# A two-layer transformer with routed experts: first expert slots begin after 52 of 64 tiles are routed

**Profiler page.** One profiled execution on the slowest core, in us unless ns is written; L12 is line 12 of the kernel. 1 busy time (PEld: TensorE's weight loads), 2 busy tenths in 40 slices (PEclk: granted clock), 3 DMA queues, 4 the chain that ended last, 5 costly groups with the idle time before them and its releaser, 6 DMA issues. The chain is left out here.

```text
span 987.5 us, 28464 instructions
## 1 busy us (share of the span) xinstructions
PE 808.6 (82%) x9490; PEld 669.7 (68%) x9490; DVE 637.2 (65%) x2166; ACT 576.6 (58%) x1341; POOL 518.2 (52%) x645
## 2 busy tenths in 40 slices
PE   2799999999999415999994478878858989869997
PEld 1577777777777315999983255555637868759996
DVE  5688889888889352444463499999844555325554
ACT  2698889889887203666663377777756631113332
POOL 5012166566574763444445777777101635716777
PEclk9999999999999557999997699999979989969999
DMA  7011122122125533444333233333140213244441
GB/s 221 23 35 35 29 61 61 56 63 62 57 69 179 161 88 95 131 130 133 138 107 90 64 79 80 83 80 77 32 146 23 104 57 120 107 133 146 137 124 53
DMA packets 73720, 90.58 MB, mean 92 GB/s; under 512 B 24048, under 2 KB 56181, under 8 KB 73104
## 3 DMA queue, kind: packets, MB, share of 16 engines
q1 hardware_dynamic: 53872, 48.91, 17.0%
q0 software_dynamic: 17152, 39.36, 12.0%
q10 hardware_dynamic: 2592, 0.95, 0.5%
HBM read 50.47 MB, written 35.01 MB: 87 GB/s over the span
## 5 line engine op out<-in xcount | busy, mean ns | idle before, releaser
L1184 POOL DMA_INDIRECT f_rows_in<-f_xn_all,f_pos_i x128 | 124.9, 976 | 48.4 <-issue 37.9
L787 POOL DMA_INDIRECT a_got<-f_rows_out,f_pos_i x128 | 123.0, 961 | 42.2 <-issue 35.7
L1582 POOL DMA_INDIRECT out<-f1e_y,f1e_ids x72 | 76.4, 1062 | 43.8 <-DVE f1e_y L1641 27.1
L1184 POOL DMA_INDIRECT f_rows_in<-f1r_xn_all,f_pos_i x64 | 61.4, 960 | 72.0 <-DVEq L1251 30.7
L1590 POOL DMA_DIRECT2D f_rows_out<-f0e_y x80 | 43.9, 548 | 87.4 <-DVE f0e_y L1644 69.8
L394 DVE TENSOR_REDUCE a_mx<-a_ps_s 128x16 f32<-128x1024 f32 x64 | 77.7, 1214 | 14.3 <-PE a_ps_s L617 14.2
L630 PE MATMUL a_ps_t<-ident,a_pr 128*128 128x128 f32 x512 | 77.5, 288 | 10.9 <-ACT a_both L565 5.0
L1694 ACT ACTIVATE f0e_hT<-f0e_ps_h,f0e_w 128x256 f32<-128x256 f32 (+1 forms) x160 | 63.7, 449 | 38.4 <-PE f0e_ps_h L1724 38.4
L1644 DVE TENSOR_TENSOR f0e_y<-f0e_ps_y,f0e_w 128x256 f32<-128x256 f32 (+1 forms) x80 | 31.8, 397 | 80.0 <-PE f0e_ps_y L1734 80.0
L533 ACT ACTIVATE a_prT<-a_ps_t 128x512 f32<-128x512 f32 x128 | 69.5, 594 | 18.2 <-PE a_ps_t L630 18.2
L630 PEld LDWEIGHTS a_ps_t<-ident,a_pr 128*128 128x128 f32 x512 | 56.9, 144 | 33.9 <-ACT a_pr L526 21.4
(11 more groups left out here) (302 smaller groups left out, 2000.5 us busy)
## 6 DMA issues: line engine op xcount, KB each, us to landing
f1e_x<-f_rows_in SPq DMA_DIRECT2D x32, 272.0 KB, 2.8
f0e_x<-f_rows_in SPq DMA_DIRECT2D x64, 128.0 KB, 2.0
f_rows_out<-f0e_y POOLq DMA_DIRECT2D x64, 128.0 KB, 2.0
f_w<-in_f_w SPq DMA_DIRECT2D x16, 257.0 KB
x_sb<-in_x SPq DMA_DIRECT2D x4, 1024.0 KB, 6.4
ctxT<-in_ctxT SPq DMA_DIRECT2D x32, 128.0 KB, 5.6
a_kx<-a_kb SPq DMA_DIRECT2D x128, 32.0 KB
a_ctxT<-in_ctxT SPq DMA_DIRECT2D x32, 128.0 KB
```

What stands on the lines that cost most here:

```text
L787: pool.indirect_dma_start(got[:, n, k, :], None, N.rows_out[0:N.most, :], bass.IndirectOffsetOnAxis(ap=N.pos_i[:, k, t:t + 1], axis=0)).th ...
L1184: pool.indirect_dma_start(N.rows_in, bass.IndirectOffsetOnAxis(ap=N.pos_i[:, k, t:t + 1], axis=0), self.xn_all[:, t, :], None).then_inc(se ...
L1582: pool.indirect_dma_start(rows_of_out, bass.IndirectOffsetOnAxis(ap=ids[:, n, u:u + 1], axis=0), y[:, n, u, :], None, bounds_check=B * S - ...
```

**Timings so far.**

- median of 3 runs: 988.64 us
- profiled execution: 989.01 us, span 987.5 us
- TensorE busy: 808.6 us (82%)
- VectorE busy: 637.2 us (65%)
- ScalarE busy: 576.6 us (58%)
- GpSimd busy: 518.2 us (52%)

**Reference program.**

```python
x = x + attention0(layernorm(x), ctx)          # 16 heads of 8, causal, keys and values from ctx
x = x + moe0(layernorm(x))                     # moe0 itself returns its input plus the experts' result
x = x + attention1(layernorm(x), ctx)          # 2 heads of 64
x = x + moe1(layernorm(x))                     # top 1 of 8 experts (gated) and a shared expert

def moe0(xt):                                  # 16 experts, the best 2 per token, hidden size 256
    probs = softmax(xt @ Wr + br)
    w, idx = top_k(probs, 2)
    w = w / sum(w)
    h = gelu(xt @ W1[e] + b1[e])               # for each chosen expert e
    o = h @ W2[e] + b2[e]
    return xt + sum over the two choices of w * o
```

**Patch.** The attention stage routes and sends tiles 0 to 51 (`EARLY`), and makes a table of the first 36 slots (`KNOWN`) from full pairs of blocks of these tiles alone. The rest, the norm and logits of tiles 60 to 63, choice and rank of tiles 56 to 63, 24 sends, the clearing of the rows behind each region and the table of the other 44 slots, is done between the slots of a new expert stage of its own, `late_routing_and_experts`. Its loops are written out. Results are stored in slot order at fixed places, and each token's result position is worked out in slots 21 to 45 by comparing it with the bounds of three segments per expert. The sum of x and the normed rows moves from the first 64 slots, one in two, to slots 28 to 59, one each. `choose` and `places` treat both choices in one instruction. The function `experts` keeps only the final, gated stage.

```diff
+EARLY = 52
+KNOWN = 36
 def layer0_attention(nc, A, R, N, K):
-    CHUNKS = [8] * 6 + [4] * 4
+    CHUNKS = [8] * 6 + [4] * 2
-    LAST = NG + LATE
+    LAST = NG
...
-            K.clear_tails(sp, R.zeros[:, :, :], N.experts // 2)
+            K.clear_spare(sp, R.zeros[:, :, :])
+            sp.wait_ge(K.cleared, 16)
+            sp.wait_ge(K.ew_loaded, 16 * K.loads)
...
-            for t in range(sent, TILES):
-                K.send(pool, max(c for c in range(len(CHUNKS)) if FIRST[c] <= t), t, t + 1)
-            pool.wait_ge(K.sent, 16 * TILES * N.top)
+            pool.wait_ge(K.sent, 16 * EARLY * N.top)
...
+                if i == NG:
+                    K.early_slots(dve)
+                    dve.sem_inc(slots_done, 1)
...
             passes(body)
-            K.starts(dve)
-            K.slots_by_partition(dve)
-            K.outs_by_partition(dve)
-            dve.sem_inc(slots_done, 1)
+            statistics(NG - 1, 1)
+            aggregate(NG // 2 - 1)
             dve.wait_ge(table_ready, 1)
-            K.keep_slots(dve, ps_s[0:1, 0, 0:3 * P])
+            K.keep_early(dve, ps_s[0:1, 0, 0:2 * P])
...
+    def early_slots(self, dve):
+        E, pair, used = self.N.experts, self.by_partition, self.used
+        ends, found, at = self.ends[:, 0:E], self.found[:, 0:E], pair[:, 0:1]
+        a = self.cumulated(dve, 1)
+        step(dve.tensor_scalar(ends, a[:, 0, :], 2.0, None, ALU.mult),
+             dve.scalar_tensor_tensor(self.bounds[:, :, 1], self.own[:, 0, :], float(SLOT), self.start[:, :], ALU.mult, ALU.add))
+        step(dve.scalar_tensor_tensor(self.offset[:, 0:E], ends, -float(P), self.bounds[:, :, 1], ALU.mult, ALU.add),
+             dve.tensor_scalar(found, ends, self.place[:, 0:1], None, ALU.is_le))
+        step(dve.tensor_reduce(at, found, AX.X, ALU.add))
+        step(dve.scalar_tensor_tensor(found, self.segment[:, 0:E], at, self.offset[:, 0:E], ALU.is_equal, ALU.mult))
+        step(dve.tensor_reduce(used[:, 2:3], found, AX.X, ALU.add))
+        step(dve.tensor_tensor(pair[:, 1:2], used[:, 2:3], self.place_row[:, :], ALU.add))
...
+def late_routing_and_experts(nc, A, R, N, K):
+        # SyncE
+            for i in range(ALL):
+                if i == KNOWN_BODIES:
+                    sp.wait_ge(slots_kept, 2)
+                    sp.wait_ge(K.cleared, 16 * E)
+                    sp.wait_ge(K.sent, 16 * (TILES - EARLY) * N.top)
+                body(i)
+                if i in BLANK_AFTER:
+                    sp.wait_ge(K.tail_ready, 1)
+                    K.blank_rows(sp, mybir.EngineType.SP, R.zeros[:, :, :], BLANK_AFTER[i], BLANK_AFTER[i] + 4)
...
+        # GpSimd
+            for n in range(SENT_FIRST):
+                send(n)
+            for J in range(NS):
+                store(J)
+                if SENT_FIRST + J < (TILES - EARLY) * N.top:
+                    send(SENT_FIRST + J)
+                if FIRST_SUM <= J < FIRST_SUM + GROUPS:
+                    add_norm(J - FIRST_SUM)
...
+        # VectorE, after the bias and the weight copy of slot J
+            def late(J):
+                if J == 1:
+                    K.positions(dve, rank_ps, 0, LAST_CHUNKS[0], CHUNK)
+                if J == 4:
+                    last_logits()
+                if J == 5:
+                    K.choose(dve, LAST_CHUNKS[1], CHUNK)
+                if J == 7:
+                    K.positions(dve, rank_ps, 1, LAST_CHUNKS[1], CHUNK)
+                if J == 8:
+                    K.blocks_of(dve)
+                if J == 10:
+                    K.total = K.cumulated(dve, K.groups)
+                if J == 12:
+                    K.starts(dve, K.total)
+                if J == 14:
+                    K.segments(dve)
+                if J == 15:
+                    K.slots_by_partition(dve)
+                    dve.sem_inc(slots_done, 1)
+                if J == 16:
+                    K.shifts(dve)
+                if J == 19:
+                    dve.wait_ge(table_ready, 1)
+                    K.keep_slots(dve, ps_n[0:1, :, :].rearrange("p a c -> p (a c)"), P, KNOWN, slots_kept)
+                if FIRST_PART <= J < FIRST_PART + 3 * PARTS:
+                    move((J - FIRST_PART) // 3, (J - FIRST_PART) % 3)
...
+            def move(part, step):
+                rows = slice(PART * part, PART * part + PART)
+                at = N.pos[:, :, :].rearrange("p k (t a) -> p (k t) a", a=1)[:, rows].broadcast_to([P, PART, 3 * E])
+                over = lambda t: t[:, :, :].rearrange("p (a e) s -> p a (e s)", a=1).broadcast_to([P, PART, 3 * E])
+                if step == 0:
+                    dve.tensor_tensor(passed_bounds[:, :, :], at, over(K.bounds), ALU.is_ge).then_inc(move_link, 1)
+                if step == 1:
+                    dve.tensor_tensor(passed_bounds[:, :, :], passed_bounds[:, :, :], over(K.turns), ALU.mult).then_inc(move_link, 1)
+                if step == 2:
+                    dve.tensor_reduce(moved[:, rows], passed_bounds[:, :, :], AX.X, ALU.add).then_inc(move_link, 1)
...
+        # TensorE, between the two products of slot J
+            def late(J):
+                if J == 0:
+                    K.rank_matmuls(pe, rank_ps, 0, CHUNK)
+                if J == 2:
+                    pe.wait_ge(K.kept, 2)
+                    for v in range(4):
+                        last = pe.transpose(ps_n[:, v, :], K.xn_all[:, TILES - 4 + v, :], R.ident[:, :])
+                if J == 4:
+                    pe.wait_ge(nT_ready, 1)
+                    pe.wait_ge(K.read, 1)
+                    for v in range(4):
+                        for half in range(2):
+                            tokens = slice(half * S, (half + 1) * S)
+                            last = pe.matmul(ps_l[tokens, v * E:(v + 1) * E], nT[:, v, tokens], wr[:, :], start=True, stop=True)
+                if J == 6:
+                    pe.wait_ge(l_ready, 1)
+                    K.rank_matmuls(pe, rank_ps, 1, CHUNK)
+                if J == 17:
+                    pe.wait_ge(slots_done, 1)
+                    for column in range(2):
+                        last = pe.matmul(ps_n[0:1, column, :], K.by_partition[:, column:column + 1], R.ident[:, :], start=True, stop=True)
```

More of the change, by code:

```diff
@@ L460, in body @@
                         K.places(dve, c, FIRST[c], CHUNKS[c])
-                    if PLACES[c] == i == RANKED[c] and added:
+                        if c == EARLY_CHUNK:
+                            K.early_pairs(dve)
+                    if PLACES[c] == i == RANKED[c]:
                         K.positions(dve, rank_ps, c, FIRST[c], CHUNKS[c])
@@ L1091, in __init__ @@
         if not final:
[L1092 to L1096, removed]
+            self.rows_out = nc.dram_tensor(f"{tag}_rows_out", (self.pairs * SLOT + self.singles * P, C), F32, kind="Internal").ap()
+            self.pos_out = sb("pos_out", [P, top, TILES], I32)
         self.w = sb("w", [P, experts, width])
@@ new lines, in __init__ @@
+        self.segment, self.ends, self.offset, self.found = (sb(n, [P, G * E + 1]) for n in ("segment", "ends", "offset", "found"))
+        self.slot_p, self.place, self.place_row = (sb(n, [P, 1]) for n in ("slot_p", "place", "place_row"))
+        self.used, self.by_partition = sb("used", [P, 4]), sb("by_partition", [P, 2])
+        if not N.final:
+            self.bounds, self.turns = sb("bounds", [P, E, 3]), sb("turns", [P, E, 3])
+        self.ew_loaded, self.ws_loaded = sem("ew_loaded"), sem("ws_loaded")
@@ L1161, in blank_rows, with clear_spare, clear_tails @@
                 queue.dma_start(N.rows_in[bass.ds(row, P), :], blank[:, 0, :]).then_inc(self.cleared, 16)
-    def clear_tails(self, sp, blank, last):
+    def clear_spare(self, sp, blank):
         N = self.N
-        clears = N.experts + 1
         sp.dma_start(N.rows_in[N.spare:, :].rearrange("(p u) c -> p u c", p=P), blank).then_inc(self.cleared, 16)
[L1168 to L1173, removed]
+    def clear_tails(self, sp, blank):
+        self.clear_spare(sp, blank)
+        sp.wait_ge(self.tail_ready, 1)
+        self.blank_rows(sp, mybir.EngineType.SP, blank, 0, self.N.experts)
+        sp.wait_ge(self.cleared, 16 * (self.N.experts + 1))
         sp.wait_ge(self.ew_loaded, 16 * self.loads)
@@ L1246, in places @@
         step, N, tiles = self.step, self.N, slice(first, first + n)
[L1247 to L1250, removed]
+        ranks = self.rank[:, 0:n, :].rearrange("p (a t) e -> p a t e", a=1).broadcast_to([P, N.top, n, N.experts])
+        step(dve, dve.tensor_tensor(self.prod[:, :, 0:n, :], N.hit[:, :, tiles, :], ranks, ALU.mult))
+        step(dve, dve.tensor_reduce(N.pos[:, :, tiles], self.prod[:, :, 0:n, :], AX.X, ALU.add))
+        step(dve, dve.tensor_copy(N.pos_i[:, :, tiles], N.pos[:, :, tiles]))
         dve.sem_inc(self.routed, 1)
@@ L1263, in starts, with keep_early, blocks_of @@
+    def keep_early(self, dve, turned):
+        N = self.N
+        dve.tensor_copy(N.slot_e[0:1, LEAD:LEAD + KNOWN], turned[:, 0:KNOWN])
```

(145 more changed lines are left out.)

348 lines of the change are left out of this document (209 added, 139 removed).

**Predicted.** GpSimd's sends were taken to bound the end of attention, and a busy TensorE the expert stage. Terms -35.7 + 3 + 3 + 4 - 2 gave -28 us, with contention -27, so 962 us, range 951 to 973.

**Effect.** The edit saved 3.8% of the run time.

The changed kernel took 950.66 us (median of 4 runs, 949.52 to 955.35) against 989.34 us of the kernel before beside it, a ratio of 0.9621 with a 95% interval of 0.9584 to 0.9657: 38.7 us shorter by the medians, 37.5 us by the ratio, and 34 to 41 us by its interval. The profiled execution has a span of 947.8 us against 987.5 us.

A forecast was written before the change was run, and what follows sets the result against it.

The forecast's parts named there:

- The start moves up by 35.7 us: Between attention and first expert slot: experts start once tiles 0 to 51 are sent, 374.38 - 338.70 = 35.7 us sooner.
- VectorE's early table: Before the first expert slot: the early slot table, a dozen small VectorE steps, is likely done by the last needed request.
- 8 to 9 us given back in the expert stage: Expert stage: late routing between slots costs 3 + 3 + 4 us, less 2 us, with some contention at the start.
- Moves of positions: From slot 21, 24 slots each get a 768-element VectorE operation, 0.92 us; at 1.86 of 1.9 us some stretch: 4 us.
- Waits between the engines in slots 0 to 19: Expert slots 0 to 19: some 60 VectorE steps of about 0.2 us, with waits between engines, lose 3 us.
- TensorE's added products: Expert stage: the last twelve tiles' transposes, router and rank products add some 3 us on TensorE.
- Contention at the start: Start of the expert stage: some contention, taking the sum from -28 to -27 us.
- GpSimd's store and request in one slot: Expert stage: GpSimd's store plus send, about 1.8 us, just fits in a slot of 1.9 us.
- The removed shift and table load: Position shift at the end of the expert stage and ScalarE's table load fall away: 2 us back.
- The sum, -27 us: Whole kernel: -35.7 + 3 + 3 + 4 - 2 = -28 us, with some contention -27, so 962 us.
- The range of 951 to 973 us: Whole kernel: range around the predicted 962 us; chance of faster by over 0.5% was 0.94.
- The way to a slower kernel: Expert stage: added VectorE work does not overlap, 22 + 12 + 6 us, 40 in all, about 993 us; chance of slower 0.03.

The follow-up runs named there:

- second pair: Kernel before and changed kernel, both unchanged, each profiled once more: 989.27 us (10 runs) and 952.76 us (4 runs).
- second measurement: The changed kernel, unchanged, measured again: 952.76 us (4 runs), ratio to before 0.964 (0.9583 to 0.9697).
- seven profiles: Before twice, before with fused steps, changed kernel twice, without moves, with 24 requests back: 989.34, 989.27, 985.09, 950.66, 952.76, 949.7, 980.28 us.

**Why the prediction was right, and what it mis-sized.**

The main cause of the measured outcome: GpSimd sends the normed rows to the experts' buffer at one request every 1.263 us, and the last 24 requests, 35.7 us with 5.3 us of pauses between them, stood between attention and the first slot of the expert stage (a slot is 256 or 128 rows of one expert). Letting the experts begin when 52 of 64 tiles are sent took them out; the last needed request went out 36.4 us earlier (337.97 instead of 374.38 us) and the first expert matmul started 36.3 us earlier (344.36 instead of 380.70 us). When 24 requests without a use were put back at this place in the changed kernel, it took 980.28 instead of 950.66 us.

- **The start moves up by 35.7 us: right.** It moved by 36.3 us, and by 35.8 us in a second pair of profiles (378.7 to 342.9 us). The estimate counted from the last request of tile 51 to the last of all in the old trace, 35.7 us, and so took the pauses in as well. VectorE's early table was ready 7 us before it was needed.
- **How such requests are to be read.** GpSimd shows 0.95 us for the last request and then waits 2.38 us until the data have landed. The Trainium skill says of requests whose descriptors GpSimd's own processors write (SWDGE) that the profiler's end "is when the last DSP finishes generating descriptors" (Perfetto Trace Analysis, DMA Instruction — SWDGE (GPSIMD)), so the row is the making of the request and not its transfer; the 2.38 us behind the row agree with that.
- **8 to 9 us given back in the expert stage: direction right, size too large.** The prediction had 3 us of products on TensorE, 3 us of waits and 4 us for moves of positions, less 2 us for removed work, and 1 us for contention. By the time from first expert matmul to the second attention's first gather it is 3.4 us (153.92 to 157.35), and 2.8 us in the second pair. This is the step that missed.
  - Moves of positions (24 operations on VectorE that turn each token's buffer position into its result position), 4 us: the mis-sized term. The prediction added mean durations, 514 + 425 + 920 ns, and had VectorE at 1.86 of the 1.9 us of a slot. The durations came out so (494, 425 and 951 ns), but the copy and the move each start 0.07 to 0.10 us before the instruction ahead has ended, so that the means count this time twice: VectorE is busy for about 1.69 of 1.99 us from slot to slot, 8.66 and 8.59 of 10 us, and waits 0.30 us for TensorE. TensorE stayed busy for 10.00 of 10 us. With the moves left out the kernel took 949.7 us and this stage 156.6 us, so they cost 0.8 us at most, and 0.7 us of that is the clock at the stage's start.
  - Waits between the engines in slots 0 to 19, 3 us: TensorE's gaps are 1.66 us in the 20 us in which they lie.
  - TensorE's added products, 3 us: its busy time rose by 3.55 us over the stage (146.45 to 150.00 us), and in the second pair by 1.96 us (147.68 to 149.64), with the same 34 instructions added. The two agree once the clock is taken out: the first 10 us of the stage ran at a mean granted clock of 0.80 and then 0.70 in the first pair, and of 0.67 and then 0.74 in the second, which is 1.0 us more and 0.7 us less. That leaves 2.6 and 2.7 us of added work.
  - Contention at the start, 1 us: no run shows any; in the first pair 1.0 us of this size came from the clock.
  - GpSimd's store and request in one slot, "about 1.8 us": they come every 1.93 to 2.10 us (stores at 374.30, 376.40 and 378.33 us), about as long as a slot, and TensorE has no gap there.
  - The removed shift and table load, 2 us back: at the end of the stage TensorE's idle time in two windows of 10 us is 1.50 + 2.03 = 3.5 us before and 0.19 + 1.05 = 1.2 us after, but the windows do not hold the same slots, so this only agrees in size. The load of ScalarE's table did not fall away: it moved from 382.29 us, behind the first expert matmul, to 340.58 us, ahead of it, and TensorE waits as long for ScalarE's first results in both stages (1.8 us).
- **The sum, -27 us: too small by some 10 us.** Start and stage together make 36.3 - 3.4 = 32.9 us, 33.0 us in the second pair; this is 6 us more than forecast, nearly all of it from the give-back. The first pair of profiles differs by 39.7 us, the second by 36.1 us. The rest, 6.8 and 3.1 us, lies behind the first gather, and the prediction had nothing there. Two parts of it can be told apart. In the shared expert's stage, 4.9 and 1.3 us: with 844 or 845 matrix instructions and 10 us of idle time each, it took 115.8 and 117.0 us in two profiles of before and 110.9 and 115.7 us in two of after, at granted clocks of 0.96, 0.94, 1.00 and 0.96. Two executions of the changed kernel alone differ by 4.8 us there, so this part is the clock of single executions, and luck where it adds to the gain of one pair. The fused routing steps, the one part of the change that reaches this stage, left the time as it was (ratio 1.0004, 0.9978 to 1.0031). Outside this stage, 1.9 and 1.8 us: a difference of this size stands between all profiles of the old and of the new kernels, and about 1 us of it is idle time of TensorE behind the shared expert's stage; its cause was not tested. With it the gain is 34.8 us, inside the interval of 34 to 41 us (and in that of a second measurement, 0.9583 to 0.9697, or 30 to 41 us).
- **The range of 951 to 973 us** ended just above the median of 950.66 us. The give-back had been added up too high, and a gain behind the expert stage had no term.
- **The way to a slower kernel**, added VectorE work that does not overlap with TensorE's (about 993 us), did not come about. VectorE's busy time in the 170 us from the first expert matmul rose by 24 us (74.95 to 99.13 us), while TensorE's idle time from there to the first gather stayed the same: 153.92 - 146.45 = 7.5 us before and 157.35 - 150.00 = 7.4 us after.

**What to carry to other kernels.**

Where two stages are parted by "everything has been sent", look at which part of it the next stage's first work needs: here 36 of 80 slots could be fixed from 52 of 64 tiles, and the rest of the routing fitted between them. Price such a move by the last request that still has to be waited for, in the old trace, pauses included. And price the added work on an engine by whether its results are late, not by how full it gets: VectorE at 8.6 of 10 us beside a TensorE at 10.00 of 10 us cost at most 0.8 us.

**What the runs showed of the hardware.**

TensorE's granted clock differed between executions of one kernel after the same pause. In two executions of the changed kernel TensorE was busy 3.20 of 5 us with the same 33 instructions; the next 5 us then ran at 0.53 with 32 instructions in one and at 1.00 with 59 in the other. Such drops made the shared expert's stage 110.8 to 117.0 us long in seven profiles of nearly the same work. At the start of the expert stage, behind 12 to 43 us in which TensorE did nothing, the clock was 0.50 for the first 4 to 6 us in every profile, though TensorE was busy in nearly all of them. By the mean clocks of the first 10 us, 0.65 to 0.80, this costs an estimated 2 to 3.5 us of the stage's 154 to 157 us. The Trainium skill (Advanced Engine Details and Errata, Clock Domains) says that on this chip the array's clock is gated to 1.2 GHz when idle and is throttled by the power limiter as well; the low level of 0.50 in the pauses between stages (504 to 514 us in the changed kernel, with 0.00 us busy) agrees with the first, and no run here shows which of the two made the drops inside the stage.

A request of GpSimd for 128 rows cost 0.96 us and 0.30 us between two of them in the attention stage: 24 in a row to another buffer took as long as those to the experts' buffer, 1.263 us each. Between stores, inside the busy expert stage, they showed a mean of 1023 ns.
